# Two heads' scores for the row maxima in the two halves of TensorE's array

### What does this kernel compute?

```python
x = x + L0_attn(layernorm(x))   # causal attention, biases, projection
x = x + L0_ffn(layernorm(x))    # 8 experts, each row goes to 2 of them
x = x + L1_attn(layernorm(x))   # attention without a mask
x = x + L1_ffn(layernorm(x))    # gated feed-forward, inputs and weights rounded to FP4 in blocks of 16
# either attention, per head:
w = softmax(q @ k.T * 8 ** -0.5)   # 512 x 512
attn = w @ v
```

### What was edited?

The rows of a stack are laid out by half of the array. Of the four heads in a group, the first two keep eight of their nine blocks in rows 0 to 63, the other two in rows 64 to 127; the ninth block (third part times third part) lies in the other half, with the maxima's rows, so that the maxima's matmul reads 64 rows and leaves that block out, and the exponentials' matmul still reads all 128 rows. The two matmuls of a pair of heads are issued one after the other on different halves, each into its own PSUM bank. The maxima's scores are all issued in the middle of the slot, behind the burst of probabilities with values. Two pairs of banks rotate for VectorE's work, three banks for ScalarE's. In layer_one one reduction reads a pair of banks (2 x 512); in layer_zero each head keeps its own. A group's stacks are loaded by 14 transfers instead of 6, and the maxima's rows by 6 instead of 3. In layer_one the feed-forward's "up" matmuls are taken two by two.

```diff
+def stack_parts(sp, stacks, scratch, g, stacked):
+
+    for which, stack in enumerate(stacks):
+        for half in range(2):
+            slots = g * HG + 2 * half
+            base = which * PARTS * P * S + slots * S
+
+            def copy(row, part, step, blocks):
+
+                sp.dma_start(stack[row:row + blocks * D, slots:slots + 2, :].rearrange("p h t -> p (h t)"),
+                             bass.AP(scratch.tensor, base + part * P * S, [[step * P * S, blocks], [H * S, D], [1, 2 * S]])
+                             ).then_inc(stacked, 16)
+
+            for i in range(PARTS):
+                blocks = PARTS if half == 0 or i < PARTS - 1 else PARTS - 1
+                if which == 0:
+                    copy(HALF * half + SLAB * i, i, 0, blocks)
+                else:
+                    copy(HALF * half + SLAB * i, 0, 1, blocks)
+            if half:
+                copy(0, PARTS - 1, 0, 1)
+
+
+def stack_max(sp, stack, rowmaxT, g, max_rows):
+
+    for half in range(2):
+        slots = g * HG + 2 * half
+        for i in range(PARTS):
+            row, src = MAX_ROWS[half] + i, (2 * i + half) * 2 * TT
+            sp.dma_start(stack[row:row + 1, slots:slots + 2, :].rearrange("p h (t q) -> p (h t) q", q=P),
+                         rowmaxT[src:src + 2 * TT, :]).then_inc(max_rows, 16)
...
-S_BANKS = 3
-T_BANKS = 4
+S_PAIRS = 2
+T_BANKS = 3
...
                 if j == HG // 2:
+                    if self.max_quad(s) is not None:
+                        for pair in range(2):
+                            use("s", ("max", self.max_quad(s), pair))
                     for key in self.due(middle, s):
                         use(ring_of[key[0]], key)
                 if self.exp_quad(s) is not None:
                     use("t", ("exp", self.exp_quad(s), j))
-                if self.max_quad(s) is not None:
-                    use("s", ("max", self.max_quad(s), j))
             for key in self.due(end, s):
                 use(ring_of[key[0]], key)
...
+                return s_pairs[at[key] % S_PAIRS]
+
+            def take_max(a, pair):
                 b, quad = divmod(a, QUADS)
                 g, t = divmod(quad, TT)
-                bank = written(("max", a, j))
-                if t == 0 and j == 0 and b * G + g >= 2:
+                banks = written(("max", a, pair))
+                if t == 0 and pair == 0 and b * G + g >= 2:
                     dve.wait_ge(rowmax_step, 4 * (b * G + g - 1))
                 t = TT - 1 - t
-                c = j * TT + t
-                scores = bank[:, 0:keys(t)]
-                nc.vector.tensor_tensor_reduce(scores, scores, m["mask_rows_q"][:, S - keys(t):S], 1.0, LOWEST,
-                                               ALU.add, ALU.max, rowmax[:, g % 2, c:c + 1]).then_inc(s_read, 1)
+                for half in range(2):
+                    c = (pair + 2 * half) * TT + t
+                    scores = banks[:, half * S:half * S + keys(t)]
+                    last = nc.vector.tensor_tensor_reduce(scores, scores, m["mask_rows_q"][:, S - keys(t):S], 1.0, LOWEST,
...
-            def scores_for_max(a, j):
+            def scores_for_max(a, pair):
                 b, quad = divmod(a, QUADS)
                 g, t = divmod(quad, TT)
-                h_ = g * HG + j
-                if t == 0 and j == 0:
-                    pe.wait_ge(stacked[g], 96 * (b + 1))
-                bank = s_bank(("max", a, j))
+                if t == 0 and pair == 0:
+                    pe.wait_ge(stacked[g], 16 * STACK_DMAS * (b + 1))
+                banks = s_pair(("max", a, pair))
                 t = TT - 1 - t
-                nc.tensor.matmul(bank[:, :], q_stack[b % 2][0:MAXROW, h_, t * P:(t + 1) * P],
-                                 k_stack[b % 2][0:MAXROW, h_, :], start=True, stop=True).then_inc(s_mm, 1)
+                for half in range(2):
+                    rows, h_ = slice(HALF * half, HALF * (half + 1)), g * HG + pair + 2 * half
+                    last = nc.tensor.matmul(banks[:, half * S:(half + 1) * S], q_stack[b % 2][rows, h_, t * P:(t + 1) * P],
+                                            k_stack[b % 2][rows, h_, :], start=True, stop=True)
+                last.then_inc(s_mm, 1)
...
-            def up(b, t):
-                bank = s_bank(("up", b, t))
-                nc.tensor.matmul(bank[:, 0:HID], xqT[:, t * P:(t + 1) * P], m["w_in_T"][:, 1, :],
-                                 start=True, stop=True).then_inc(s_mm, 1)
+            def up(b, k):
+                pair = s_pair(("up", b, k))
+                for i in range(2):
+                    t = 2 * k + i
+                    last = nc.tensor.matmul(pair[:, i * S:i * S + HID], xqT[:, t * P:(t + 1) * P], m["w_in_T"][:, 1, :],
+                                            start=True, stop=True)
+                last.then_inc(s_mm, 1)
...
                         if uses.exp_quad(s - 1) is not None:
                             probs_v(uses.exp_quad(s - 1))
+                        if a is not None:
+                            for pair in range(2):
+                                scores_for_max(a, pair)
...
                     if e is not None:
                         scores_for_exp(e, j)
-                    if a is not None:
-                        scores_for_max(a, j)
...
-            def take_max(a, j):
+                return s_pairs[at[key] % S_PAIRS]
+
+            def take_max(a, pair):
                 b, quad = divmod(a, QUADS)
                 g, t = divmod(quad, TT)
-                bank = written(("max", a, j))
-                if t == 0 and j == 0 and b * G + g >= 2:
+                banks = written(("max", a, pair))
+                if t == 0 and pair == 0 and b * G + g >= 2:
                     dve.wait_ge(rowmax_step, 4 * (b * G + g - 1))
-                c = j * TT + TT - 1 - t
-                nc.vector.tensor_reduce(rowmax[:, g % 2, c:c + 1], bank[:, :], X_AXIS, ALU.max).then_inc(s_read, 1)
+                largest = rowmax[:, g % 2, :].rearrange("p (k i t) -> p i k t", k=2, t=TT)[:, pair, :, TT - 1 - t]
...
             for s in slots:
-                for j in range(HG):
-                    if j == HG // 2:
-                        for kind, b, k in due(MIDDLE, s):
-                            if RING[kind] == "s":
-                                read(kind, b, k)
-                    if uses.max_quad(s) is not None:
-                        take_max(uses.max_quad(s), j)
+                if uses.max_quad(s) is not None:
+                    for pair in range(2):
+                        take_max(uses.max_quad(s), pair)
+                for kind, b, k in due(MIDDLE, s):
+                    if RING[kind] == "s":
+                        read(kind, b, k)
...
-        psum = [ctx.enter_context(nc.psum_tensor(f"bank{i}", [P, S], F32)) for i in range(8)]
+        m["bank_pairs"] = [ctx.enter_context(nc.psum_tensor(f"pair{i}", [P, 2 * S], F32)) for i in range(2)]
+        psum = [pair[:, k * S:(k + 1) * S] for pair in m["bank_pairs"] for k in range(2)]
+        psum += [ctx.enter_context(nc.psum_tensor(f"bank{i}", [P, S], F32)) for i in range(4, 8)]
```

More of the change, by code:

```diff
@@ L39 @@
 PARTS = 3
-STACK = PARTS * PARTS * D
-MAXROW = 96
+HALF = P // 2
+SLAB = PARTS * D
+MAX_ROWS = (96, 32)
+STACK_DMAS = 14
+MAX_DMAS = 2 * PARTS
 SCALE = float(D) ** -0.5
@@ L73, in load_constants, with rows_of @@
         block = ctx.enter_context(nc.Block())
+        def rows_of(stack, half, first, end):
+            by_group = stack[first:end, :, :].rearrange("p (g j) t -> p g (j t)", j=HG)
+            return by_group[:, :, half * 2 * S:(half + 1) * 2 * S]
         def zero(eng, stack, cleared):
-            eng.memset(stack[P // 2:P, :, :].rearrange("p h t -> p (h t)").bitcast(U32), 0).then_inc(cleared, 1)
+            for half in range(2):
+                first = HALF * (1 - half)
+                eng.memset(rows_of(stack, half, first, first + HALF).bitcast(U32), 0).then_inc(cleared, 1)
         @block.gpsimd
@@ L116, in _ @@
             for i in range(2):
-                dve.wait_ge(k_cleared[i], 1)
-                rows = m["k_stack"][i][MAXROW:MAXROW + PARTS, :, :].rearrange("p h t -> p (h t)").bitcast(F32)
-                nc.vector.memset(rows, MINUS_ONES).then_inc(k_cleared[i], 1)
+                dve.wait_ge(k_cleared[i], 2)
+                for half, row in enumerate(MAX_ROWS):
+                    nc.vector.memset(rows_of(m["k_stack"][i], half, row, row + PARTS).bitcast(F32), MINUS_ONES).then_inc(k_cleared[i], 1)
         @block.sync
@@ L420, in stack @@
                     sp.wait_ge(t_mm, group_end("exp", b - 2, g))
[L421 to L429, removed]
+                stack_parts(sp, (q_stack[b % 2], k_stack[b % 2]), scratch, g, stacked[g])
             def parts(b, which):
@@ L439, in max_out @@
                 sp.wait_ge(t_read, at[("rowmax", b, g)] + 1)
[L440 to L443, removed]
+                stack_max(sp, q_stack[b % 2], rowmaxT, g, max_rows)
             def fill_spare():
```

(50 more changed lines are left out.)

48 lines of the change are left out of this document (23 added, 25 removed).

### What did one profiled run look like?

One profiled execution on the slowest core, in us unless ns is written; L12 is line 12 of the kernel. 1 busy time (PEld: TensorE's weight loads), 2 busy tenths in 40 slices (PEclk: granted clock), 3 DMA queues, 4 the chain that ended last, 5 costly groups with the idle time before them and its releaser, 6 DMA issues.

```text
span 2372.0 us, 45088 instructions
## 1 busy us (share of the span) xinstructions
PE 2055.0 (87%) x13603; PEld 1063.9 (45%) x13603; DVE 1618.5 (68%) x4772; ACT 1392.9 (59%) x3097; POOL 1062.3 (45%) x1777
## 2 busy tenths in 40 slices
PE   2999999999998828999739989999988999999984
PEld 1455445454554418999613333333333333333333
DVE  3888778787887532322137888887788888878854
ACT  0466656666665613444306777777766776777772
POOL 6433745546545240000165656555564655554222
PEclk7899999999999958999859999999999999999996
DMA  5232222222222014444322212111211212121100
GB/s 173 83 91 66 85 76 78 82 66 88 75 79 78 21 45 141 142 139 144 99 71 64 74 54 68 57 56 56 60 58 55 68 51 61 53 63 49 46 6 14
DMA packets 154335, 174.12 MB, mean 73 GB/s; under 512 B 38448, under 2 KB 122096, under 8 KB 153968
## 3 DMA queue, kind: packets, MB, share of 16 engines
q1 hardware_dynamic: 144464, 153.85, 21.5%
q0 software_dynamic: 8192, 16.79, 2.4%
q10 hardware_dynamic: 1440, 0.60, 0.1%
HBM read 120.30 MB, written 49.28 MB: 71 GB/s over the span
## 4 chain that ended last, share of the span: by engine, by line
PE 26%; DVE 13%; issue 6%; ACT 4%; POOL 2%; DMA 0%; SPq 0%; ACTq 0%; DVEq 0%; POOLq 0%
PE bank L1560 8%; PE bank L1538 7%; DVE l_rowmax L1770 6%; PE bank L1548 6%; ACT l_probs L1679 2%; DVE l_h L1790 1%; PE bank L1593 1%; PE bank L1631 1%; PE bank L1574 1%; DVE l_hq L199 1%; DVE l_stats L1804 1%; DVE l_hq L222 1%; DVE l_hq L216 1%; PE bank L1621 1%; POOL l_chosen_rows L1362 1%
## 5 line engine op out<-in xcount | busy, mean ns | idle before, releaser
L1770 DVE TENSOR_REDUCE l_rowmax<-bank 128x1 f32<-128x512 f32 x1024 | 642.4, 681 | 130.0 <-PE bank L1538 119.4
L1679 ACT ACTIVATE l_probs<-bank 128x512 f32<-128x512 f32 x1024 | 549.5, 604 | 145.6 <-PE bank L1548 143.8
L865 DVE CUSTOM_DVE_ANT_0 bank<-bank,mask_rows_q 128x512 f32<-128x512 f32 (+3 forms) x1024 | 476.1, 517 | 115.9 <-PE bank L625 105.7
L781 ACT ACTIVATE l_probs<-bank 128x512 f32<-128x512 f32 (+3 forms) x1024 | 390.1, 442 | 179.2 <-PE bank L637 158.6
L1538 PE MATMUL bank<-k_stack,q_stack 96*128 96x512 bf16 x1024 | 396.7, 389 | 74.1 <-DVE l_rowmax L1770 49.4
L1548 PE MATMUL bank<-q_stack,k_stack 128*128 128x512 bf16 x1024 | 388.0, 382 | 4.5 <-ACT l_hqT L1713 2.8
L625 PE MATMUL bank<-k_stack,q_stack 96*128 96x512 bf16 (+3 forms) x1024 | 316.8, 314 | 32.8 <-DVE l_rowmax L865 22.0
L635 PE MATMUL bank<-q_stack,k_stack 128*128 128x512 bf16 (+3 forms) x1024 | 307.4, 308 | 4.2 <-ACT l_rowmaxT L797 2.8
L1560 PE MATMUL bank<-l_probs,v_aug 128*32 128x512 f32 x2048 | 274.5, 608 | 33.1 <-ACT l_probs L1679 28.2
L637 PE MATMUL bank<-mask_rows_k,ident_bf 128*128 128x128 bf16 x1024 | 221.5, 221 | 0.0
L649 PE MATMUL bank<-l_probs,v_aug 128*32 128x512 f32 (+3 forms) x2048 | 193.3, 450 | 32.2 <-issue 16.2
(11 more groups left out here) (259 smaller groups left out, 3021.8 us busy)
## 6 DMA issues: line engine op xcount, KB each, us to landing
q_stack<-scratch SPq DMA_DIRECT2D x384, 96.0 KB
k_stack<-scratch SPq DMA_DIRECT2D x384, 96.0 KB
experts_w<-in_w SPq DMA_DIRECT2D x72, 256.0 KB, 2.5
scratch<-l_q_parts SPq DMA_DIRECT2D x32, 384.0 KB, 2.7
scratch<-l_k_parts SPq DMA_DIRECT2D x32, 384.0 KB, 3.0
experts_rows<-rows_in SPq DMA_DIRECT2D x72, 128.0 KB, 2.1
rows_out<-experts_y SPq DMA_DIRECT2D x72, 128.0 KB, 2.1
q_stack<-l_rowmaxT SPq DMA_DIRECT2D x384, 4.0 KB
```

The source lines that it names most:

```text
L781: nc.scalar.activation(probs[:, (a * HG + j) % PSLOTS, c0:S], bank[:, c0:S], ACT.Exp, scale=SCALE).then_inc(t_read, 1)
L865: nc.vector.tensor_tensor_reduce(scores, scores, m["mask_rows_q"][:, S - keys(t):S], 1.0, LOWEST, ALU.add, ALU.max, rowmax[:, g % 2, c:c + ...
L1679: nc.scalar.activation(probs[:, (a * HG + j) % PSLOTS, :], bank[:, :], ACT.Exp, scale=SCALE).then_inc(t_read, 1)
L1770: nc.vector.tensor_reduce(rowmax[:, g % 2, c:c + 1], bank[:, :], X_AXIS, ALU.max).then_inc(s_read, 1)
```

### How long did it take before?

| what | before |
|---|---|
| median time | 2370.53 us |
| profiled execution's own time | 2373.72 us |
| its span in the profile | 2372.0 us |
| TensorE busy (matmuls) | 2055.0 us, 87% |
| VectorE busy | 1618.5 us, 68% |
| ScalarE busy | 1392.9 us, 59% |
| GpSimd busy | 1062.3 us, 45% |
| mean granted clock of TensorE | 0.945 |
| DMA packets, moved | 154335, 174.12 MB |

### What was predicted before the run?

The prediction took TensorE to bound both attention stages, with the ring eating most of the halves' gain. It summed 25 to 35 us won in the first and 20 to 30 us in the second, about 55 us: 2315 us, range 2235 to 2395.

### Faster or slower?

The edit cost 8.5% of the run time.

The changed kernel takes 2573.29 us (median of 8 runs, 2568.67 to 2577.68) where the kernel before takes 2371.19 us: a ratio of 1.085, 95% interval 1.084 to 1.087. It is 202 us slower.

What follows compares the result with a forecast made beforehand.

Steps and rivals of the forecast that it cites:

- the sum behind the ring: Over both attention stages: 25 to 35 us won in the first, 20 to 30 us in the second, together about 55 us.
- the ring: In an attention slot: exponentials end 1.46 us after the third score matmul starts, then burst 1.00, maxima 0.46; about 2.95 us.
- slots with projections or feed-forward matmuls: Attention slots whose extra matmuls can fill the gap before the burst; only these were to keep the maxima matmuls' gain.
- four buffered banks instead of three: PSUM banks for VectorE's reductions: were to spare TensorE some waits on VectorE; no separate size given.
- the way to end slower: Ring rules nearly every slot and the queue delivers late: 0.1 to 0.2 us on 256 slots, about 2410 us; slower 0.27.
- the two halves run together: On TensorE's array: the four maxima matmuls of a slot shrink from 0.92 to about 0.46 us, 118 us in the second stage.
- TensorE was the limit: Both attention stages lean on TensorE: busy 607 of 650 us in the first, 872 of 950 us in the second.

### Why was the prediction wrong?

The forecast was 2315 us, a gain of 55 us; the kernel took 2573 us, outside the range that ended at 2395 us.

The main cause of the slowdown is the order in which TensorE gets its work: all maxima matmuls of a slot behind the burst (the matmuls of probabilities with values), and the transposes of the burst's output right behind them. With this order and, from the third sequence of each stage on, no more transfers than before the change, the kernel took 2548.5 us; with the same transfers and one pair of maxima matmuls ahead of the burst, the other at the end of the slot, 2384.9 us. The order thus costs 163.5 us there. With all transfers kept, undoing the order brought the time from 1.085 to 1.041 times that of the kernel before, some 105 us less. The second cause is the queue: 20 transfers per group instead of 9 cost 105 us in the kernel before, with nothing else changed, and 99 us in the changed kernel with the order undone (2484.0 against 2384.9 us, on two chips with the same time before). The two overlap: the order with few transfers raises the time by 6.8% (of which some 1% are the transfers that the first two sequences of each stage kept), the transfers alone by 4.4%, both together by 8.5%. In the first stage each alone brings one of the 16 sequences from 48.5 us to 53 or 54 us, so taking one away there wins little; in the last stage, where a sequence has 69 us for the same issues, the order does most of it: 73.3 us with the order alone, 70.2 us with the transfers alone, 74.0 us with both.

Point by point:

- The step that failed is the sum behind the ring: it had the first stage won by 25 to 35 us and the last by 20 to 30 us, and they were lost by 108 and 88 us. The forecast saw that with the maxima behind the burst every slot runs through a ring: from a tile's last two scores to the end of its exponentials, the burst, the maxima, and the next tile's scores. It put the ring at about 2.95 us (its terms 1.46, 1.00 and 0.46 make 2.92), no shorter than the slot of 2.84 us before, and still summed a gain, from slots with projections or feed-forward matmuls that would fill the gap, and from four buffered banks instead of three. The ring measured 3.10 us: 1.56 us from the third score to the burst, 1.00 us for the burst and 0.54 us for the maxima. Clean slots, those without other work, thus lost 0.26 us each, and the others did not pay it back: TensorE's waits for exponentials rose from 18.7 to 40.5 us in 750 us of the last stage. Three banks instead of four are not what lengthened the ring: the fourth score did wait 0.26 us for one, but the burst started when the tile's last exponential had ended (0.05 us after it), and that score had started 0.48 us earlier.
- The other part of that step is the wait for VectorE's banks. The forecast counted "four buffered banks instead of three" as a help that spares TensorE waits. In fact they are two entries, both taken by the maxima just before the outputs' transposes, which therefore wait for a reduction that has hardly begun: 0.66 to 2.90 us, once per group. TensorE's waits for VectorE's reductions rose from 39.0 to 57.3 us in 750 us. Moving these transposes to the end of the slot won 105 of the 163.5 us, and spreading the pairs the remaining 59 us. In the last stage the first step took 22.7 us out of 750 us from the transposes' wait for VectorE, the second brought the waits for exponentials from 45.6 to 17.4 us; so both mechanisms have a share, though the two steps were not tried in the other order.
- The queue was put at nothing in the sum and named as the way to end slower, together with the ring, at "0.1 to 0.2 us on 256 slots", or about 2410 us. Both mechanisms were right and the price was far too low: the queue alone cost 105 us. The kernel before already showed the price of an issue: 2.24 us for three into the query stacks, 1.25 us for three into the key stacks, 1.84 us for three of maxima. At these prices the change's 28, 28 and 24 issues of a sequence come to 47 us, where a sequence of the first stage took 48.5 us.
- That the two halves run together was right: four maxima matmuls took 0.54 us in a bunch (0.46 was forecast). But that saving holds for the bunch alone. Set between 128-row scores they took 0.64 us, the scores beside them became slower, and the clean slot came to 2.77 us, only 0.07 us under the 2.84 us before.
- That TensorE was the limit was read from its busy share, 92 and 93%. The runs neither prove nor refute it, for in the order of the change a clean slot is set by the ring, and in the spread order TensorE's own sequence got hardly shorter. What the halves could not speed up is the reading of their results. The Trainium skill's page "TensorEngine Tiling (Array Packing)", section "PSUM Bottleneck", says that tiling speeds up TensorE but not the emptying of PSUM, which after a fourfold speed-up may become the bottleneck. The trace agrees with the first part: VectorE's reductions of a slot went only from 2.47 to 2.35 us (about 2.3 was forecast). That they became the limit is not shown.

What stays open is how much a kernel with the order and the queue both put right would win. The run that comes nearest (2384.9 us, equal to the kernel before) still issued all transfers in the first two sequences of each stage, which cost it some 26 us; an estimate from its later sequences, 0.9 to 1.5 us shorter in the last stage and 0.1 to 0.7 us in the first, is 15 to 35 us over 16 sequences. It also moved fewer bytes, and whether that helped it, beside fewer issues, was not tried; in the kernel before the same bytes in more transfers were enough to lose 105 us. The bank that ScalarE lost was worth nothing in the kernel before (three banks there: ratio 1.001); in the changed order this was not tried.

### What carries over to other kernels?

Work that is made cheap on an engine may have been what covered another engine's latency: before moving it, follow the round trip that it hid, and look at what now stands directly behind it in its ring of buffers. Count buffers in entries between a write and the next use, not in banks. And before splitting transfers, multiply their number by the issue time in the queue's timeline and hold it against the period of the stage that feeds on it.

### What did the runs show of the hardware?

- Issuing a transfer of stacks or maxima cost the queue 0.38 to 0.75 us however little it moved: maxima transfers of 4 KB took 1.84 us for three before, those of 2 KB 4.08 us for six after. The Trainium skill's page "DMA: Bandwidth & Descriptors", section "Issuing engines are not separate DMA queues", calls the time to initiate a transfer usually small relative to the transfer itself. In the first stage of the changed kernel it was not small: 47 of the 54.6 us of a sequence went into issuing, while the DMA engines were 22% busy.
- A stall of TensorE was paid for twice. Around its 2.90 us of standing still in the changed kernel, by stretches (window, length, engines, granted clock, DMA):

```profile
1944.00:1948.00 4.00, 3.65 (x25) 0.74 (x21) 3.93 (x10) 2.32 (x5) 0.83 (x4) 1.00 0.15 42
1948.00:1951.00 3.00, 0.19 (x3) 0.05 (x1) 3.00 (x7) 0.26 (x1) 2.46 (x3) 1.00 0.01 1
1951.00:1953.50 2.50, 2.27 (x8) 0.84 (x8) 1.53 (x3) 1.40 (x3) 1.92 (x6) 0.64 0.02 3
1953.50:1955.50 2.00, 1.77 (x10) 0.32 (x12) 0.00 (x0) 2.00 (x4) 1.92 (x3) 0.60 0.11 40
1955.50:1960.00 4.50, 4.50 (x34) 2.13 (x31) 4.19 (x4) 2.86 (x6) 0.52 (x1) 1.00 0.25 87
```

Once TensorE worked again, the granted clock fell from 1.00 (2.4 GHz) to 0.64 and 0.60, so it spent most of that time at the lower level of 1.2 GHz, and the burst in it took 1.72 us instead of 1.07 us. From 1955.5 us on the clock was 1.00 again.
- A pair of 64-row matmuls set between 128-row matmuls took 0.32 us (1903.76 to 1904.08), two pairs in a bunch 0.54 us: alone a pair costs more than half of a bunch. Two 128-row scores ahead of such a pair took 0.54 us to the pair's start, where the eight score matmuls of the kernel before, on 96 and 128 rows in turn, took 0.23 us each. Going from 128 rows to a half and back cost more here than staying; why, no run shows.
